# Windowed attention: keys projected a strip ahead, first scores and first output projection issued earlier

**Profile.** One profiled execution on the slowest core, in us unless ns is written; L12 is line 12 of the kernel. 1 busy time (PEld: TensorE's weight loads), 2 busy tenths in 40 slices (PEclk: granted clock), 3 DMA queues, 4 the chain that ended last, 5 costly groups with the idle time before them and its releaser, 6 DMA issues. The chain is left out here.

```text
span 3278.4 us, 149972 instructions
## 1 busy us (share of the span) xinstructions
PE 3038.6 (93%) x63612; PEld 2326.7 (71%) x63612; DVE 2250.3 (69%) x4158; ACT 2018.6 (62%) x4288; POOL 853.7 (26%) x2721
## 2 busy tenths in 40 slices
PE   6999999989989989989899857999999999999898
PEld 3765756746747747657657514888888888888798
DVE  4877867867868868768778648666666666666344
ACT  5866867858858758768668547555555555555210
POOL 3632623604505405315225200111111111111000
PEclk9999999999999999999999977999999999999899
DMA  1221221221222122122212272232323323232698
GB/s 39 49 67 59 49 76 50 49 80 46 48 81 45 41 84 48 38 87 49 65 59 49 65 122 62 71 87 86 87 83 88 88 84 90 85 87 82 153 253 256
DMA packets 210051, 261.44 MB, mean 80 GB/s; under 512 B 28617, under 2 KB 187797, under 8 KB 201051
## 3 DMA queue, kind: packets, MB, share of 16 engines
q1 hardware_dynamic: 209371, 251.71, 28.6%
HBM read 122.17 MB, written 78.08 MB: 61 GB/s over the span
## 5 line engine op out<-in xcount | busy, mean ns | idle before, releaser
L1351 DVE COPY gf<-psb 128x512 f32<-128x512 f32 x800 | 515.6, 686 | 321.9 <-PE psb L1183 313.2
L595 ACT ACTIVATE shared<-ps,nmax 128x256 f32<-128x256 f32 x1568 | 616.0, 476 | 191.8 <-DVE nmax L688 190.4
L1290 ACT ACTIVATE gf<-psb 128x512 f32<-128x512 f32 x800 | 435.6, 595 | 441.1 <-PE psb L1183 440.9
L688 DVE TENSOR_REDUCE nmax<-ps 128x2 f32<-128x512 f32 x784 | 505.4, 686 | 174.7 <-PE ps L432 173.6
L346 POOL COPY ksel<-kT 128x64 f32 x1568 | 321.9, 247 | 621.3 <-DVE kT L769 585.2
L1183 PEld LDWEIGHTS psb<-vcur,ms 114*128 114x128 bf16 x12800 | 400.6, 98 | 80.7 <-issue 77.9
L1183 PE MATMUL psb<-vcur,ms 114*128 114x64 bf16 x12800 | 444.9, 193 | 9.4 <-issue 8.3
L444 PE MATMUL ps<-ident,shared 128*128 128x128 f32 x3136 | 440.2, 284 | 8.8 <-ACT probT L604 5.7
L444 PEld LDWEIGHTS ps<-ident,shared 128*128 128x128 f32 x3136 | 344.7, 143 | 145.6 <-issue 136.5
L604 ACT ACTIVATE probT<-ps 128x512 f32<-128x512 f32 x784 | 431.8, 619 | 3.0 <-PE ps L444 3.0
L358 POOL COPY vsel<-vtok 64x256 f32 x784 | 320.3, 434 | 434.9 <-PE ps L460 429.7
(11 more groups left out here) (132 smaller groups left out, 3633.8 us busy)
## 6 DMA issues: line engine op xcount, KB each, us to landing
vsel<-vtok SPq DMA_DIRECT2D x784, 64.0 KB, 2.0
spectrum_scratch<-shared SPq DMA_DIRECT2D x32, 792.0 KB
product_scratch<-zst SPq DMA_DIRECT2D x99, 256.0 KB, 3.3
xin<-spectrum_scratch SPq DMA_DIRECT2D x49, 512.0 KB, 5.4
mix<-const_part_join_dram SPq DMA_DIRECT2D x49, 512.0 KB, 4.8
yin<-product_scratch SPq DMA_DIRECT2D x48, 384.0 KB
xs<-in_x_dram SPq DMA_DIRECT2D x8, 1568.0 KB, 6.7
x_scratch<-xs SPq DMA_DIRECT2D x8, 1568.0 KB, 5.2
```

Of the source, the lines that this page charges most:

```text
L595: nc.scalar.activation(prob[:, w % 2, hp, :], ps[:, hp, 0:TOPK * WT], ACT.Exp, bias=nmax[:, w % 2, hp:hp + 1]).then_inc(exp_done, 1)
L688: nc.vector.tensor_reduce(nmax[:, w % 2, 2 * a:2 * a + 2], ps[:, 2 * a:2 * a + 2, 0:TOPK * WT], AX.X, ALU.max, negate=True).then_inc(max_d ...
L1290: nc.scalar.activation(dst, src, ACT.Copy).then_inc(g_evac1, 1)
L1351: nc.vector.tensor_copy(dst, src).then_inc(g_evac0, 1)
```

**Old kernel.**

- median of 3 runs: 3281.91 us (3273.21 to 3283.76)
- the profiled execution's own time: 3280.25 us
- its span in the trace: 3278.4 us
- TensorE matmul busy: 3038.6 us (93%)
- VectorE busy: 2250.3 us (69%)
- ScalarE busy: 2018.6 us (62%)
- GpSimd busy: 853.7 us (26%)
- mean granted TensorE clock: 0.967
- attention of all 8 images: about the first 1850 us of the span

**Computes.**

```python
x = _ln_c(x)                                  # layer norm over channels
proj = xw @ W_qkv + b_qkv                     # xw: 49 windows x 64 tokens x 128
logit = einsum('npc,nqc->npq', q_win * SCALE, k_win)   # window means
topk_logit, r_idx = top_k(logit, 4)
k_sel, v_sel = gather of the 4 windows named by r_idx
attn = softmax(einsum('bmqc,bmkc->bmqk', q_h * SCALE, k_sel))
o = einsum('bmqk,bmkc->bmqc', attn, v_sel)
lepe = depthwise 3x3 conv of v + lepe_b
x = x + (o + lepe) @ W_o + b_o
...                                           # then layer norm over tokens, spectral filter
```

**Change tried.** TensorE issues the keys of strip k + 1 between the queries and the values of strip k, and the keys of strip 0 ahead of its queries; VectorE evicts keys in the same order. The one semaphore of queries and keys becomes two. TensorE issues the scores of window 0 ahead of the wait for all value copies, and VectorE takes their maxima ahead of the last strip's value copies. The output projection of strip 0 goes in front of the value products of the last window, and its residual in front of that window's division. The wait for the last window's eviction moves to the norm, where its PSUM banks are written again.

```diff
@@ norm_step (TensorE)
                     if k >= 2:
+                        if which and k == 2:
+                            pe.wait_ge(o_evac, NWIN * b + NWIN + 2)
                         pe.wait_ge(inverted, n - 1)
@@ whole_image (TensorE)
+                    def keys(k):
+                        if k >= 2:
+                            pe.wait_ge(k_done, 7 * b + k - 1)
+                        nc.tensor.matmul(ps[:, 2 * (k % 2) + 1, 0:ROW], wqkv[:, C:2 * C], image(xn, k), start=True, stop=True).then_inc(k_ready, 1)
+
+                    keys(0)
                     for k in range(NW):
                         xk = image(xn, k)
                         p = 2 * (k % 2)
                         if k >= 2:
                             pe.wait_ge(q_done, 14 * b + 2 * k - 2)
-                            pe.wait_ge(k_done, 7 * b + k - 1)
-                        nc.tensor.matmul(ps[:, p, 0:ROW], wqkv[:, 0:C], xk, start=True, stop=True).then_inc(qk_ready, 1)
-                        nc.tensor.matmul(ps[:, p + 1, 0:ROW], wqkv[:, C:2 * C], xk, start=True, stop=True).then_inc(qk_ready, 1)
+                        nc.tensor.matmul(ps[:, p, 0:ROW], wqkv[:, 0:C], xk, start=True, stop=True).then_inc(q_ready, 1)
+                        if k + 1 < NW:
+                            keys(k + 1)
...
                     pe.wait_ge(q_done, 14 * b + 14)
-                    pe.wait_ge(vt_done, 28 * b + 28)
-                    pe.wait_ge(v_done, 7 * b + 7)
                     for k in range(NWIN + 2):
                         if k < NWIN:
                             scores(b, k)
+                        if k == 0:
+                            pe.wait_ge(vt_done, 28 * b + 28)
+                            pe.wait_ge(v_done, 7 * b + 7)
+                        if k == NWIN + 1:
+                            project(b, 0)
                         if 0 <= k - 1 < NWIN:
                             transposes(b, k - 1, 0)
                             transposes(b, k - 1, 1)
                         if k >= 2:
                             values(b, k - 2)
-                    pe.wait_ge(o_evac, NWIN * b + NWIN + 2)
-                    project(b, 0)
@@ whole_image (ScalarE)
-                        act.wait_ge(qk_ready, 14 * b + 2 * k + 1)
+                        act.wait_ge(q_ready, 7 * b + k + 1)
@@ whole_image (VectorE)
+                    def keys(k):
+                        dve.wait_ge(k_ready, 7 * b + k + 1)
+                        nc.vector.tensor_scalar(image(kT, k), ps[:, 2 * (k % 2) + 1, 0:ROW], bk[:], None, ALU.add).then_inc(k_done, 1)
+
+                    keys(0)
                     for k in range(NW):
-                        dve.wait_ge(qk_ready, 14 * b + 2 * k + 2)
-                        nc.vector.tensor_scalar(image(kT, k), ps[:, 2 * (k % 2) + 1, 0:ROW], bk[:], None, ALU.add).then_inc(k_done, 1)
+                        if k + 1 < NW:
+                            keys(k + 1)
...
                         if k >= 1:
                             spread_tokens(b, k - 1)
+                    maxima(b, 0)
                     spread_tokens(b, NW - 1)
                     dve.wait_ge(v_done, 7 * b + 7)
                     alone(dve)
                     for k in range(NWIN + 3):
-                        if k < NWIN:
+                        if 0 < k < NWIN:
                             maxima(b, k)
+                        if k == NWIN + 2:
+                            residual(b, 0)
                         if k >= 3:
                             inverse_sum(b, k - 3)
...
                         if k >= 3:
                             normalise(b, k - 3)
-                    residual(b, 0)
```

More of the change, by code:

```diff
@@ L211, in attention_and_dft @@
             sem, ("centre_ready", "centered", "squared", "var_ready", "std_ready", "inverted", "spread_ready", "normed"))
-        qk_ready, vv_ready, q_done, k_done, v_done, vt_done, sums_done, xsum_done, sums_ready = map(
-            sem, ("qk_ready", "vv_ready", "q_done", "k_done", "v_done", "vt_done", "sums_done", "xsum_done", "sums_ready"))
+        q_ready, k_ready, vv_ready, q_done, k_done, v_done, vt_done, sums_done, xsum_done, sums_ready = map(
+            sem, ("q_ready", "k_ready", "vv_ready", "q_done", "k_done", "v_done", "vt_done", "sums_done", "xsum_done", "sums_ready"))
         logit_ready, topk_step, route_stored, route_loaded = map(
```

**After the run.** New time over old: 0.995, so faster.

| | before | after |
|---|---|---|
| median, us | 3281.91 | 3266.44 (9 runs, 3257.87 to 3271.91) |
| ratio | | 0.995, 95% interval 0.9935 to 0.9964 (16 us less, 12 to 21) |
| span of the profiled execution | 3278.4 | 3264.6 |
| TensorE / VectorE / ScalarE / GpSimd busy, us | 3038.6 / 2250.3 / 2018.6 / 853.7 | 3039.6 / 2248.1 / 2016.7 / 854.4 |
| mean granted TensorE clock | 0.967 | 0.966 |

What follows compares the result with a forecast made beforehand. TensorE was taken to bound the projection stage, leaving gains only at two seams, each passed once per image: 0.6 + 1.2 = 1.8 us per image, 14 us over 8 images, giving 3268 us. Range 3253 to 3281 us.

Steps and rivals of the forecast that it cites:

- Projection stage: From 276 to 294 us TensorE is busy 18.00 of 18.00 us; issuing keys one strip ahead gains nothing inside it.
- End of the windows: Handover from last attention rows to normalisation: first centring product near 447.3 instead of 448.58, 1.2 us gained per image.
- Start of the windows, order of work: First scores near 296.0 instead of 297.58, 1.6 us earlier; mostly given back; second maxima about 300.6 instead of 301.19.
- Start of the windows, what it is worth: The 0.6 us gained at the second maxima counted in full in the sum of 1.8 us per image.
- the half clock: TensorE's half clock at 302 to 306 us, expected to stay, as about 3 us of idle remain in one piece.
- a clock that stays up: Contrary case at the start of the windows: 2 us more per image, 3252 us; no separate chance given.

**Why the prediction was right in its time, and wrong about the start of the windows.**

**The main cause.** The change saved 16 us (12 to 21) of 3282, and most of that is the end of the window stage: with the first output projection and its residual moved under the last value products, and nothing else changed, the kernel took 12.5 us less (8 to 17). The other half of the change, keys a strip ahead and first scores issued before all value copies, changed nothing by itself: ratio 0.9999 (0.9984 to 1.0014). The two together are, within the intervals, the whole change.

**Projection stage: right.** The forecast was that it is bound by TensorE and gains nothing from issuing keys ahead. TensorE is busy for 17.95 of 18 us in it after the change as it was for 18.00 before, and the keys ahead alone gave a ratio of 0.9997 (0.9981 to 1.0013).

**End of the windows: right.** The forecast was 1.2 us an image, 9.6 us. From the transposes of the last window to the first centring product the trace has 4.92 us instead of 6.06, 1.14 us less an image; the run with this part alone measured 12.5 us with 9.6 inside its interval. The gain was kept because nothing overtakes: the stage behind it took 21.68 us, before 21.63.

**Start of the windows, order of work: right.** The forecast was that the first scores come 1.6 us earlier, that most of it is given back since the first maxima delay the last value copies, and that 0.6 us stay at the second maxima. In the trace the first scores came 20.94 instead of 22.52 us after the image's start (the first product of its projection stage), and the second maxima (VectorE's maxima of the second window's scores) gained 0.46 us. VectorE did the copies behind the maxima, at 297.35 us, although their transposes had been done since 295.4. The Trainium skill says the same of such queues (PSUM — Partial Sum Buffer, Engine vs sequencer instructions: ScalarE, VectorE and GpSimd work strictly first in, first out); the trace agrees.

**Start of the windows, what it is worth: wrong.** The step that failed is the one that carried those 0.6 us on to the end of the image (5 us of the sum of 14). It took for granted that the lead would last, and it expected the half clock to stay as it was. Neither held: the lead is half as long once the clock is held up (next paragraph), and the half clock changed its length. In the profiled execution before the change TensorE ran at half of its full clock (1.2 instead of 2.4 GHz) for 6.8 us at this place in each of the eight images. After it, the profiled execution had 3.4 us in five images and 10.2 us in three. From the second scores on TensorE is busy without a break there (52 matmuls in 4 us at half clock, 92 at full clock), so the clock sets the pace: the ninth window started 46.7 us after the start of the projection in the kernel before, at 45.4 us in images with the short stretch and at 47.6 us with the long one. In the trace with this half of the change alone the long stretch fell on five of images 1 to 7, and the mean of the seven was 46.9 us, 0.2 us worse than before: the early scores had gained nothing by then. That is one execution (3274.69 us, where the median was 3281.82); which lengths the others had is not on record.

**The check on it.** If the clock and not the order decides, then holding the clock up must make the old order as good as the new. With idle products (matmuls whose result nobody reads) on TensorE in the pauses, the kernel before took 20 us less (ratio 0.9939, 0.9921 to 0.9958); its second maxima came 25.74 us after the image's start, its first value product at 29.73 and its ninth window at 45.27 us. The changed kernel with idle products had them at 25.51, 29.51 and 45.19 us. So at full clock the order leads by 0.23 us at the second maxima, half of the 0.46, and by 0.22 at the first value product; the 0.08 us at the ninth window is less than the spread between images there (44.8 to 45.8 us). The changed kernel with idle products took 3251.15 us, 12 us less than without by the ratios to the kernel before (0.9914 and 0.995), 1.5 us an image; the forecast had named 2 us an image, and 3252 us, for a clock that stays up.

**What chooses the short or the long stretch** was not settled. In the trace of this half alone, image 1 (long) and image 2 (short) have the same work at the same distance from their start, to 0.01 us, up to the second window. The length goes with the moment at which the clock fell: in this trace and in that of the whole change, images 1 to 7, every short stretch began 24.1 us or more after the image's start and every long one 23.9 us or less. Why it fell at that moment is not shown. The Trainium skill (TensorE: Matmul & The Clock Gate, What's actually happening) says of a kernel's start that the number of slow matmuls varies from run to run with a free-running phase of the hardware. The traces agree in that equal instruction streams got unequal stretches; that it is this phase, no run here shows. The kernel before had the middle length, 6.8 us, in every image of its trace; the mean of eight images was 6.0 us in the trace of the whole change and 8.5 us in that of this half alone. So the change replaced a steady cost by a varying one of a similar size.

**Keys ahead** was not needed for the early scores. With the old order and all else changed, GpSimd's gather began 2 us later and was still in time, the last value transposes started 0.5 us earlier, the first scores 0.43 us earlier, and the kernel took 3253.92 us (ratio to before 0.9924, 0.9901 to 0.9948), against a ratio of 0.995 with the keys ahead. The intervals overlap, so of the difference only the 0.43 us an image is shown.

So the time came out as forecast, 3266 for 3268 us, with a start worth nothing where 5 us were counted, and an end whose measured 12.5 us is 3 above its 9.6, inside what that measurement leaves open. That the total fitted so closely is luck in part.

**What to carry to other kernels.**

A seam, a place where one stage hands over to the next, that each image passes once is priced from one instruction ahead of it to one behind it, and then followed some windows further: 1.6 us won at the first scores were 0.2 at the second scores, and with this half of the change alone nothing on average at the ninth window. Where the granted clock falls behind a pause, count how long it stays down in every repetition, before and after; moving a pause can change that by more than the pause. A product or a residual that needs only early rows belongs under the last products of the stage before it.

**What the hardware showed that I had not expected.**

The length of the half-clock stretch was not a smooth matter of how long TensorE had paused: 6.8 us in all images before, behind two pauses of 1.99 and 1.38 us, and 3.4 or 10.2 us after, behind one of 2.72 us. With queries and keys in the old order and all else changed, one pause of 2.70 us had 3.4, 6.8 or 10.2 us behind it in images 1 to 7. And filling the pause with products whose result nobody reads (2.8 us of them) made the changed kernel 12 us faster, with TensorE doing more work.
